# Dead state copies dropped in the last scan, and five engine orders laid out anew, in a graph-Mamba-MoE layer

**Profiler page.** How to read it: one execution, slowest core, us unless ns; L and a number is a source line. 1 busy time by engine, 2 the same in 40 slices (tenths; PEclk the granted TensorE clock), 3 DMA queues, 4 the chain that set the end, 5 groups by cost and what they waited for, 6 DMA issues and landing times.

```text
span 247.8 us, 3115 instructions; the slowest of 8 cores (240.2 to 247.8 us)
## 1 busy us (share of the span) xinstructions
PE 195.8 (79%) x734; PEld 122.8 (50%) x734; DVE 172.7 (70%) x615; ACT 159.6 (64%) x298; POOL 154.3 (62%) x99
## 2 busy tenths in 40 slices
PE   7599999999998874999994998447965434398994
PEld 3385655554454332443453444246965321186994
DVE  2533103854483757869999974999999999995345
ACT  2522517698899967986965669989666645530540
POOL 0000002898089849999847796999999999901000
PEclk9689999999999975699998589757597955559999
DMA  5999949999289999782899723257224220000000
GB/s 112 277 300 320 300 140 268 240 284 336 70 226 282 246 303 257 141 286 79 248 260 276 288 93 127 105 148 276 87 85 157 99 85 1 0 0 5 11 3 11
DMA packets 12863, 42.33 MB, mean 171 GB/s; under 512 B 1510, under 2 KB 2102, under 8 KB 12332
## 3 DMA queue, kind: packets, MB, share of 16 engines
q1 hardware_dynamic: 12844, 42.13, 56.9%
HBM read 41.84 MB, written 0.28 MB: 170 GB/s over the span
## 4 chain that ended last, share of the span: by engine, by line
DVE 30%; PE 20%; DMA 15%; ACT 12%; issue 12%; POOL 5%; SPq 3%; POOLq 0%; ACTq 0%; DVEq 0%
DMA adj_sb<-in_adj 12%; DVE drive L734 9%; DVE HS L720 6%; PE SPARE L389 5%; DVE drive L740 5%; POOL drive L844 5%; ACT RING L591 4%; ACT L503 4%; DMA b_row<-b_rows 4%; PE SPARE L456 2%; PE HS L356 2%; SPq L314 2%; DVE prod L753 2%; PE SPARE L471 2%; DVE out_sb L818 2%
## 5 line engine op out<-in xcount | busy, mean ns | idle before, releaser
L844 POOL TENSOR_TENSOR drive<-dtu,b_row 128x768 f32<-128x768 f32 (+2 forms) x80 | 151.2, 1922 | 62.8 <-DMA b_row<-b_rows 45.2
L591 ACT ACTIVATE RING<-after,a_neg 128x512 f32<-128x512 f32 (+2 forms) x160 | 89.0, 595 | 32.1 <-DVE HS L720 24.5
L740 DVE SCALAR_TENSOR_TENSOR drive<-RING,drive 128x256 f32<-128x256 f32 (+2 forms) x96 | 49.4, 553 | 21.5 <-POOL drive L844 12.8
L356 PE MATMUL GRAPH<-adj_sb,xn 128*128 128x512 f32 (+2 forms) x128 | 49.1, 536 | 3.3 <-DMA adj_sb<-in_adj 3.3
L356 PEld LDWEIGHTS GRAPH<-adj_sb,xn 128*128 128x128 f32 x128 | 25.3, 202 | 24.5 <-issue 17.4
L389 PE MATMUL SPARE<-h_t,w_tap 128*128 128x384 f32 (+2 forms) x80 | 33.8, 579 | 2.1 <-DVE dtu L695 1.5
L734 DVE CUSTOM_DVE_ANT_0 drive<-RING,drive,faded 128x256 f32<-128x256 f32 (+1 forms) x64 | 33.0, 541 | 2.1 <-POOL faded L855 1.1
L425 PE MATMUL OWNB<-prod,consts 128*128 128x256 f32 x64 | 22.3, 492 | 15.4 <-DVE prod L753 15.4
L503 ACT ACT_TABLE_LOAD x21 | 26.9, 1283 | 10.3 <-PE SPARE L401 4.9
L720 DVE TENSOR_TENSOR_SCAN HS<-RING,state,drive 128x128 f32<-128x128 f32 x64 | 27.8, 477 | 0.1
L389 PEld LDWEIGHTS SPARE<-h_t,w_tap 128*128 128x128 f32 x80 | 16.9, 215 | 18.1 <-issue 12.3
(11 more groups left out here) (131 smaller groups left out, 208.9 us busy)
## 6 DMA issues: line engine op xcount, KB each, us to landing
adj_sb<-in_adj SPq DMA_DIRECT2D x20, 512.0 KB, 12.1
b_row<-b_rows SPq DMA_DIRECT2D x20, 512.0 KB, 4.2
adj_sb<-in_adj SPq DMA_DIRECT2D x16, 384.0 KB, 10.9
b_row<-b_rows SPq DMA_DIRECT2D x16, 384.0 KB, 5.5
w<-in_w SPq DMA_DIRECT2D x2, 1364.0 KB
c_row<-c_rows SPq DMA_DIRECT2D x2, 1024.0 KB, 6.1
xn<-in_x SPq DMA_DIRECT2D x4, 256.0 KB, 6.2
w<-in_w SPq DMA_DIRECT2D x2, 512.0 KB
```

The lines of the kernel that those rows point to most:

```text
L356: pe.matmul(GRAPH_OF[k][:, 0:T], xn[:, i, :], src[:, i % PIECE[k], :], start=(i == 0), stop=(i == JT - 1))\
L591: act.activation(RING[at % RINGS][:, 0:T], after[:, b, h, 1:T + 1], ACT.Exp, scale=a_neg[:, h, n:n + 1])\
L740: dve.scalar_tensor_tensor(mine[:, 0:W], ring[:, 0:W], 1.0, mine[:, 0:W], ALU.mult, ALU.mult, accum_out=into[:, h, n:n + 1]).then_inc(S["d ...
L844: pool.tensor_tensor(drive[:, at % DRIVES, :, 0:T], dtu[:, k % 2, :, 0:T], over(rows[:, i % B_STATES[k], :].unsqueeze(1), [P, HALVES, T]), ...
```

**Starting point.**

| what | value |
|---|---|
| median of 3 runs | 249.39 us (249.29 to 252.53) |
| the profiled execution: time, span of its slowest core | 249.72 us, 247.8 us |
| spans of the 8 cores | 240.2 to 247.8 us, granted clock 0.832 to 0.858 |
| busy in the span: TensorE, VectorE, ScalarE, GpSimd | 195.8, 172.7, 159.6, 154.3 us |
| busy from 185 to 205 us: VectorE, GpSimd | 19.93, 20.00 us |
| DMA from 70 to 95 us | 253 GB/s, share 0.90 |

**Reference program.**

```python
h = relu(adj @ layernorm(x) @ gcn_w + gcn_b)
h = layernorm(h) * ln_g + ln_b
xc, z = split(h @ w_in)                      # 256 + 256
u = silu(causal_conv4(xc) + conv_b)
dt, B, C = softplus(u @ w_xp[dt] @ w_dt + b_dt), u @ w_xp[B], u @ w_xp[C]
hst = exp(dt * A) * hst + dt * B * u         # scan over the 2048 rows
y = (hst @ C + u * D_skip) * silu(z)
x = x + y @ w_out
x = x + sum_over_top2(gate * (silu(n @ w1.T) * (n @ w3.T)) @ w2.T)   # n = layernorm(x), 8 experts
```

**Modification.**

`ORDER` holds five new lists of the same pieces. In the last own tile the copy to `state` is left out. The diff, cut to the copy and to the parts of the lists that are spoken of:

```diff
 "sp":
-  ... load_b:2-3@0 load_adj:0-4@3 load_own:0@0 load_adj:5-6@3 store_b:0@1 load_b:0-3@1 load_adj:7@3
-  load_adj:0-1@4 load_b:4@1 load_adj:2-4@4 load_b:5-6@1 load_adj:5@4 load_b:7@1 store_b:0@2 ...
+  ... load_b:2@0 load_adj:0-2@3 load_b:3@0 load_adj:3-4@3 store_b:0@1 load_b:0-3@1 load_adj:5@3 load_b:4@1
+  load_adj:6-7@3 load_adj:0-2@4 load_b:5@1 store_c:0@0 store_b:0@2 load_b:6-7@1 ...
 "pe":
-  ... own.down:3@0 own.y_skip:0@1 own.y:0-1@1 own.up3:4@0 own.y:2-6@1 own.up1:5@0 own.up3:5@0 own.y:7@1
-  own.w_out:0@1 own.down:4-5@0 own.x_turn:0@1 own.up1:0@1 own.route:0@1 own.up1:1@1 own.up3:0-1@1 ...
+  ... own.y_skip:0@1 own.y:0@1 own.up1:4-5@0 own.y:1-2@1 own.down:0-1@0 own.y:3-4@1 own.up3:3@0 own.down:2@0
+  own.up3:4@0 own.y:5-7@1 own.up3:5@0 own.w_out:0@1 own.down:3-4@0 own.x_turn:0@1 own.down:5@0 own.up1:0-2@1 ...
 "act":
-  ... own.x_turn:0@1 own.silu:0-2@1 own.route:0@1 own.silu:3-5@1 own.top_exp:0@1
+  ... own.x_turn:0@1 own.silu:0-2@1 own.route:0@1 own.top_exp:0@1 own.silu:3-5@1
 "dve":
-  ... own.hidden:2@0 sum:27-31@3 own.mix:0@0 own.step:3@0 sum:0-1@4 scan:0-1@4 ...
+  ... own.hidden:1@0 sum:0-1@4 scan:0-1@4 sum:2-3@4 scan:2-3@4 own.step:2@0 own.prod:0@1 ...
 "pool":
-  ... drive:0-13@1 fade:0@1 drive:14-15@1 ... drive:0-2@3 fade:0@3 drive:3-7@3 own.rows:0@0 drive:8-15@3 ...
+  ... drive:0-6@1 fade:0@1 drive:7-15@1 ... drive:0-9@3 fade:0@3 own.rows:0@0 drive:10-15@3 ...

                 if what == "prod":
                     at = PAIRS * k + i
                     dve.wait_ge(S["dve_ring"], 2 * (c * NS + (i + 1) * PAIR))
-                    dve.tensor_copy(state[:, :, i * PAIR:(i + 1) * PAIR], hs[:, :, :, P - 1].rearrange("p n h -> p h n")).then_inc(S["dve_carry"], 1)
+                    if k < LAST:
+                        dve.tensor_copy(state[:, :, i * PAIR:(i + 1) * PAIR], hs[:, :, :, P - 1].rearrange("p n h -> p h n"))\
+                           .then_inc(S["dve_carry"], 1)
```

More of the change, by code:

```diff
@@ L71 @@
     "sp": """
[L72 to L76, removed]
@@ L77 @@
-        load_ffn:4@0 load_b:6@3 store_b:0@4 load_b:7@3 store_c:0@1 load_c:0@1 load_b:0-7@4 store:0@0 store:0@1""",
-    "pe": """
[L79 to L87, removed]
@@ L88 @@
-    "act": """
[L89 to L99, removed]
@@ L100 @@
-    "dve": """
[L101 to L119, removed]
@@ new lines @@
+        load_x:0@0 load_w:1@0 load_x:1@0 load_adj:0@0 load_x:2@0 load_adj:1@0 load_x:3@0 load_adj:2-3@0 load_adj:0-2@1
+        load_cst:0@0 load_adj:3@1 load_w:0@0 load_adj:4-7@1 load_adj:0-3@2 store_b:0@0 load_adj:4-5@2 load_b:0-1@0
+        load_adj:6-7@2 load_b:2@0 load_adj:0-2@3 load_b:3@0 load_adj:3-4@3 store_b:0@1 load_b:0-3@1 load_adj:5@3 load_b:4@1
+        load_adj:6-7@3 load_adj:0-2@4 load_b:5@1 store_c:0@0 store_b:0@2 load_b:6-7@1 load_b:0@2 load_own:0@0 load_b:1@2
+        load_c:0@0 load_adj:3-4@4 load_b:2@2 load_adj:5@4 load_b:3@2 load_adj:6@4 load_b:4-5@2 load_adj:7@4 load_ffn:0@0
@@ new lines @@
+        store_b:0@3 load_b:6-7@2 load_b:0-1@3 load_ffn:1-3@0 load_b:2-5@3 store_b:0@4 load_ffn:4@0 store_c:0@1 load_b:6-7@3
+        load_b:0@4 load_c:0@1 load_b:1-7@4 store:0@0 store:0@1""",
+    "pe": """
+        warm:0-2@0 conv:0@0 graph:0-15@0 graph:0-1@1 g:0@0 graph:2-6@1 turn:0@0 graph:7-8@1 x:0-1@0 graph:9@1 xp:0@0
+        graph:10-11@1 dt:0-1@0 graph:12-15@1 graph:0-1@2 g:0@1 graph:2-15@2 turn:0@1 g:0@2 x:0-1@1 turn:0@2 xp:0@1
+        graph:0-2@3 dt:0-1@1 graph:3-7@3 x:0@2 graph:8@3 x:1@2 own.z:0@0 graph:9-15@3 xp:0@2 g:0@3 dt:0-1@2 turn:0@3 x:0@3
+        graph:0-1@4 x:1@3 own.y_skip:0@0 own.y:0@0 graph:2-5@4 xp:0@3 graph:6@4 dt:0-1@3 own.y:1@0 graph:7-15@4 own.y:2-4@0
+        g:0@4 own.y:5@0 turn:0@4 own.y:6-7@0 x:0-1@4 own.z:0@1 xp:0@4 own.w_out:0@0 dt:0-1@4 own.x_turn:0@0 own.route:0@0
+        own.up1:0@0 own.up3:0@0 own.up1:1@0 own.up3:1@0 own.up1:2-3@0 own.up3:2@0 own.y_skip:0@1 own.y:0@1 own.up1:4-5@0
+        own.y:1-2@1 own.down:0-1@0 own.y:3-4@1 own.up3:3@0 own.down:2@0 own.up3:4@0 own.y:5-7@1 own.up3:5@0 own.w_out:0@1
+        own.down:3-4@0 own.x_turn:0@1 own.down:5@0 own.up1:0-2@1 own.up3:0-1@1 own.route:0@1 own.up1:3@1 own.up3:2@1
+        own.up1:4-5@1 own.down:0@1 own.up3:3@1 own.down:1@1 own.up3:4-5@1 own.down:2-5@1""",
@@ new lines @@
+    "act": """
+        x_rows:0-1@0 norm_x:0-2@0 norm_x:4@0 x_rows:2@0 norm_x:5-6@0 norm_x:8-9@0 x_rows:3@0 norm_x:12-13@0 graph_z:0@0
+        a_exp:0@0 graph_g:0@0 graph_rows:0@0 graph_h:0@0 x:0-1@0 xp:0@0 graph_z:0@1 soft:0-1@0 decay:0@0 graph_g:0@1
+        decay:1-2@0 graph_rows:0@1 decay:3-11@0 graph_z:0@2 decay:12@0 graph_h:0@1 decay:13-15@0 graph_g:0@2 decay:16-19@0
+        graph_rows:0@2 x:0-1@1 graph_h:0@2 decay:20@0 xp:0@1 decay:21-25@0 soft:0-1@1 decay:26-27@0 fade:0@1 decay:28-31@0
+        decay:0-4@1 x:0-1@2 own.z:0@0 decay:5-13@1 graph_z:0@3 decay:14-15@1 xp:0@2 decay:16-17@1 graph_g:0@3 decay:18-20@1
+        graph_rows:0@3 soft:0-1@2 decay:21@1 graph_h:0@3 decay:22-31@1 fade:0@2 decay:0-7@2 x:0-1@3 decay:8-13@2 xp:0@3
+        decay:14-15@2 soft:0-1@3 decay:16-18@2 fade:0@3 decay:19-23@2 graph_z:0@4 decay:24-27@2 graph_g:0@4 decay:28-29@2
+        graph_rows:0@4 decay:30-31@2 decay:0-2@3 graph_h:0@4 decay:3-14@3 x:0-1@4 own.z:0@1 decay:15@3 xp:0@4 decay:16-17@3
+        soft:0-1@4 own.x_turn:0@0 decay:18@3 own.route:0@0 decay:19-22@3 own.silu:0@0 own.top_exp:0@0 decay:23-27@3
+        own.silu:1@0 decay:28-31@3 fade:0@4 decay:0-3@4 own.silu:2@0 decay:4-7@4 own.silu:3@0 decay:8-15@4 own.silu:4@0
+        decay:16-21@4 own.silu:5@0 decay:22-31@4 own.x_turn:0@1 own.silu:0-2@1 own.route:0@1 own.top_exp:0@1 own.silu:3-5@1""",
@@ new lines @@
+    "dve": """
+        warm:0@0 stats_x:0-1@0 nm_x:0-1@0 stats_x:2@0 nm_x:2@0 norm_x:3@0 stats_x:3@0 norm_x:7@0 norm_x:10@0 nm_x:3@0
+        norm_x:11@0 norm_x:14-15@0 graph_rows:0@0 graph_norm:0@0 prep:0@0 fold:0@0 after:0-1@0 dtu:0-1@0 graph_rows:0@1
+        sum:0-3@0 graph_norm:0@1 sum:4-16@0 graph_rows:0@2 graph_norm:0@2 sum:17-25@0 after:0-1@1 dtu:0-1@1 sum:26-31@0
+        sum:0-17@1 graph_rows:0@3 graph_norm:0@3 sum:18-19@1 after:0-1@2 sum:20-21@1 dtu:0-1@2 sum:22-31@1 sum:0-1@2
+        scan:0-1@2 sum:2-3@2 scan:2-3@2 own.prod:0@0 sum:4@2 scan:4@2 sum:5@2 scan:5@2 sum:6-7@2 scan:6-7@2 own.prod:1@0
+        sum:8@2 scan:8@2 sum:9-11@2 scan:9-11@2 own.prod:2@0 sum:12-13@2 scan:12@2 sum:14@2 scan:13@2 sum:15@2 scan:14-15@2
+        own.prod:3@0 after:0-1@3 sum:16-17@2 scan:16-17@2 sum:18-19@2 scan:18-19@2 dtu:0@3 own.prod:4@0 sum:20-21@2
+        scan:20-21@2 sum:22-23@2 scan:22-23@2 dtu:1@3 own.prod:5@0 sum:24-25@2 scan:24-25@2 sum:26-27@2 scan:26-27@2
+        graph_rows:0@4 own.prod:6@0 sum:28-29@2 scan:28-29@2 graph_norm:0@4 sum:30-31@2 scan:30-31@2 own.prod:7@0 sum:0-14@3
+        own.gate_y:0@0 own.rows:0@0 sum:15-17@3 own.norm:0@0 after:0-1@4 dtu:0-1@4 sum:18-22@3 own.top:0@0 own.step:0@0
+        own.gates:0@0 sum:23-25@3 own.hidden:0@0 sum:26-31@3 own.step:1@0 own.hidden:1@0 sum:0-1@4 scan:0-1@4 sum:2-3@4
+        scan:2-3@4 own.step:2@0 own.prod:0@1 sum:4-5@4 scan:4-5@4 sum:6-7@4 scan:6-7@4 own.step:3@0 own.prod:1@1 sum:8-9@4
+        scan:8-9@4 sum:10-11@4 scan:10-11@4 own.hidden:2@0 own.prod:2@1 sum:12-13@4 scan:12-13@4 sum:14-15@4 scan:14-15@4
+        own.step:4@0 own.prod:3@1 sum:16-17@4 scan:16-17@4 sum:18-19@4 scan:18-19@4 own.prod:4@1 sum:20-21@4 scan:20-21@4
+        sum:22-23@4 scan:22-23@4 own.prod:5@1 sum:24-25@4 scan:24-25@4 sum:26-27@4 scan:26-27@4 own.hidden:3@0 own.prod:6@1
+        sum:28-29@4 scan:28-29@4 sum:30-31@4 scan:30-31@4 own.prod:7@1 own.hidden:4@0 own.step:5@0 own.gate_y:0@1
+        own.mix:0@0 own.rows:0@1 own.hidden:5@0 own.norm:0@1 own.hidden:0-1@1 own.mix:1-2@0 own.top:0@1 own.gates:0@1
+        own.hidden:2-5@1 own.mix:0-2@1""",
@@ L120 @@
     "pool": """
-        set:0@0 drive:0-15@0 drive:0-13@1 fade:0@1 drive:14-15@1 drive:0@2 state:0@1 fade:0@2 drive:1-15@2 drive:0-2@3
-        fade:0@3 drive:3-7@3 own.rows:0@0 drive:8-15@3 drive:0@4 state:0@3 fade:0@4 drive:1-15@4 own.rows:0@1""",
+        set:0@0 drive:0-15@0 drive:0-6@1 fade:0@1 drive:7-15@1 drive:0@2 state:0@1 fade:0@2 drive:1-15@2 drive:0-9@3
+        fade:0@3 own.rows:0@0 drive:10-15@3 drive:0@4 state:0@3 fade:0@4 drive:1-15@4 own.rows:0@1""",
 }
```

**Outcome.** The kernel now needs 2.2% more time.

The kernel became slower: 255.67 us, the median of 6 runs (253.87 to 256.33), against 249.50 us for the kernel before, measured beside it (6 runs, 248.31 to 252.53). The ratio is 1.0225, with a 95% interval of 1.0154 to 1.0297: slower beyond the noise, though whether by more than 2% is not settled. The profiled execution took 253.87 us, and its slowest core, core 1, spans 252.1 us.

A forecast was written before the change was run, and what follows sets the result against it. GpSimd, making the drives, and VectorE, consuming them, were taken to pace the kernel together, with TensorE owning the output tail; gains of 1.0 + 1.5 + 0.9 + 0.5 = 3.9 us gave 245.5 us, range 241.5 to 249.8 us.

The forecast's parts named there:

- Earlier B loads win 1.5 us: Loads of tile 1's B rows, issued behind fewer adjacency pieces, shorten GpSimd's 3.8 us wait for them; counted 1.5 us.
- The rival: B loads delay three adjacency pieces, so fourth tile's graph product starts up to 6 us later; near 255 us; chance 0.09.
- The dropped copies win 1.0 us: Eight state copies dropped from VectorE in the last own tile's scan, 1.3 us in all; counted 1.0 us gain.
- The last sum of y starts 0.9 us earlier, with TensorE's two expert groups moved from in front of it: On TensorE, one expert group moves behind the last sum of y and one into the scan; gain 0.9 us.
- Another 0.5 us in the tail: In the output tail behind the last scan, moving TensorE's expert groups gains about 0.5 us more.
- The start: The stretch before GpSimd's first drive; the forecast's sum has no term for it.

**Why the prediction was wrong.**

The forecast was 245.5 us, a small gain. The measured time is 255.67 us, a ratio of 1.0225, outside the range, 241.5 to 249.8 us, and on the other side.

**The main cause.** One DMA queue, issued by SyncE in a fixed order, carries the kernel's loads and stores, and its new list puts loads behind waits that have nothing to do with them. Two places carry most of the loss. The last three of the eight adjacency pieces of tile 3 (tiles counted from 0) were put behind the store of tile 1's B rows, which waits for ScalarE; on the slowest core the queue stood there for 17 us (48.6 to 65.7 us), and the last two of these pieces left at 77.25 us, where before the change seven of the eight had gone out by 50.6 us. The last two of the eight B loads of tile 1 were put behind the stores of tile 2's rows and left at 95.1 us; before the change they had left by 84.8 us. On the slowest core TensorE then waited 2.8 us for adjacency and ran the eight matmuls behind that wait at a mean granted clock of 0.54, in 6.76 us, where another late core at 1.00 took 3.70 us; ScalarE waited 5.8 us for TensorE, VectorE 6.1 us for ScalarE, and GpSimd 5.4 us for B rows.

With these two places put right in the queue's list, and everything else as in the change, the kernel took 250.54 us, a ratio of 1.0034 (1.0004 to 1.0065) to the kernel before, run beside it, and the stretch from GpSimd's first drive (its product dt * u * B) of tile 1 to the first of tile 2 was 28.6 instead of 34.5 us on the four slowest cores; there TensorE ran the same matmuls without a wait, at 1.00. So the two places account for about 1.9 of the 2.25 per cent. Moving the B loads alone brought the ratio to 1.0120 (1.0022 to 1.0217), an interval that overlaps that of the change; the adjacency pieces alone were not moved in any run, so the split between the two is not settled. The old list is no remedy: put back whole under the new engine orders it gave a ratio of 1.0187, as GpSimd then waited 7.2 us on a late core for the last B loads of tile 2, which stood behind a store of tile 3; and the new list under the old engine orders gave 1.0225. So it is the fit of the list to the engines' orders that failed.

The trace shows the queue standing with later loads behind it. The Trainium skill says, in "DMA: Bandwidth & Descriptors", section "Anatomy of one DMA — SWDGE (gpsimd) path", which follows a DMA issued by GpSimd, that DMA engines do not wait on semaphores and that any wait happens on the issuing sequencer before dispatch. The trace agrees for these DMAs of SyncE: from 82.1 to 94.2 us the queue issued nothing, and the two B loads behind the stores began to go out 0.5 us after the start of the last of them.

**Step by step.**

- *Earlier B loads win 1.5 us.* This is the step that failed. The forecast counted on fewer adjacency pieces ahead of tile 1's B loads and did not follow the last two of these loads, which the same lines of the diff put behind a store. The 3.3 us wait that it priced was for the sixth of the eight loads, and on the slowest core it did go; in its place GpSimd waited 5.4 us for the seventh, and 4.1 us ahead of the tile's first drive. Its wait for B rows between 50 and 220 us rose from 3.8 to 9.4 us.
- *The rival.* The strongest way to a slower kernel was named with 255 us, close to what came, but its mechanism missed, so the closeness is in part luck; slower by over 2% had been given a chance of 0.09. It had the right victim, the graph product of tile 3, pushed back by B loads that pass three pieces at 2.1 us each. What held the pieces was a queue that stood still for 17 us until ScalarE arrived.
- *The dropped copies win 1.0 us.* Too high. With the copies alone dropped, VectorE's stretch of the last own tile's eight multiplications by C shrank by 0.5 us, from 32.8 to 32.3 us; in the changed kernel, where VectorE's new order puts more of the experts' work there, it was 32.9 us. The start of GpSimd's last drive and the end lay 32.0 us apart with the copies alone dropped, 32.1 us before. That GpSimd paces the last tile held: its drives there took 35.3 us with the copies and without them, and in the changed kernel too.
- *The last sum of y starts 0.9 us earlier, with TensorE's two expert groups moved from in front of it.* It did start earlier: it ended 1.3 us behind the last product instead of 1.9 us (medians of the eight cores), 0.55 us won.
- *Another 0.5 us in the tail.* It went the other way. From the end of the output projection to the transpose of the normed rows the median core took 2.3 us instead of 2.0 us, with down-projections of the experts in front, and from there to the end 21.0 us instead of 20.4 us, with one more of them behind. The tail as a whole won nothing: 32.4 us against 32.1 us from the start of GpSimd's last drive.
- *The start* was put at nothing, without a reason. GpSimd's first drive came 2.3 us later on the mean of the cores (43.5 against 41.2 us), and moving the loads of the constants back to their old place did not change it (43.4 us). Its cause stays open.

**Where the gain went.** The change does win something: with the two places put right, tile 1 took 28.6 us on the four slowest cores instead of 32.6 us before the change, and tile 2 35.7 instead of 36.8 us. That is given back in the start (2.7 us) and in tile 3 (3.3 us), where GpSimd waited up to 3.9 us for B rows that stood behind one more store. Whether the time falls below that of before once this last place is put right as well was not tried. The Trainium skill, in "Perfetto Trace Analysis", section "DMA Optimizations", suggests giving inputs to one DMA-capable engine and outputs to another, above all with loops or control flow; no run here shows what that would do.

**What to carry to other kernels.**

In a queue that one engine issues in a fixed order, read every entry as a wait for all entries behind it: for each store, ask when its producer is done, and what stands behind it that someone needs sooner. When such a list and the engines' orders are changed together, exchanging one whole list for the old one tells little, since each half alone may be about as slow as both; move single entries, those behind which the trace shows the queue standing. And when cores of one program spread apart, compare an early and a late core of the same execution: the stretch in which they part shows the wait.

**What was not expected of the hardware.**

In the profiled execution of the kernel after, each neighbouring pair of cores (0 and 1, 2 and 3, 4 and 5, 6 and 7) has one early and one late core, 6.0 to 10.2 us apart, while the pairs of the kernel before lay 1.5 to 4.6 us apart, and 2.6 to 4.6 us with the two places of the queue put right. Over all executions the step is smaller: the median gap of a pair was 8.8 us after the change, 5.5 us in the kernel before (single pairs reach 10 us there) and 4.6 us with the two places put right. So the change widens a parting that was there already. In "HBM Reference", section "Specifications (TRN2)", the Trainium skill says that the two cores of a domain share its bandwidth. No run here separates that from other reasons for the parting, so why the cores part by pairs stays open.
